# A perceiver block with mixture of experts: another column order for the third norm's rows, and list zeroing moved

## Chip, cores and metric

The kernel runs on one core of a Trainium2 chip. The metric is the device time of one execution in microseconds.

## What is computed

The input x has 16 sequences of 64 rows of 512 columns; the context has 16 x 256 rows of 512. Three sub-layers are added to x one after another:

```python
x = x + xattn(layernorm(x), ctx, mask)          # one head of 512, softmax over 256 context rows
x = x + attn(layernorm(x), w_q, w_k, w_v, w_o)  # 16 heads of 32, 64 rows each
x = x + ffn(layernorm(x))                       # 32 experts of 192, 16 small ones of 128
```

In ffn, logits of a 32 x 512 gate choose four experts per row; their softmax weights, scaled to sum one, weigh silu(x Wg) * (x Wu), which is multiplied by Wd. Expert e also brings in the small expert e // 2, whose output counts 0.05. Everything is float32.

## The kernel before

Rows are worked on in eight tiles of 128 (two sequences). For each tile there are cross attention, then self attention, then the third norm and the choice of experts. Five engines each have their own program, joined by semaphores; the order is written out by hand. TensorE works on the self attention of tile t and the cross attention of tile t+1, and turns the normed rows of tile t-1 for the gate (`xn3T`). VectorE follows with the scores' maxima and sums and with the norms: `norm_stats` gives mean and variance, GpSimd makes the reciprocal root (`power`, L519), and `norm_apply` (L1190) writes the normed rows. `third_norm` writes those of the third norm, `xn3`, in the columns' own order; SyncE stores them into `xn_scratch` in DRAM (L415).

The choice gives each row four experts and, by a running count per expert, a slot in each expert's list. GpSimd scatters pairs of row number and weight into `list_scratch` (L570). That tensor has first to hold an "empty" entry everywhere: SyncE writes 276 KB of them from an SBUF tile `empty` (L406), and GpSimd waits for that (`list_zeroed`) after its norm of tile 0 and ahead of its loop over the tiles. Each tile's scatter waits for that of the tile before. At the start SyncE loads the first inputs, then wq, wk, wv, the gate, the second tile, and wo as soon as TensorE has turned wq out of the buffer that wo is loaded into.

Then come 32 experts, in pairs. An expert's list is loaded (L456), its rows are gathered from `xn_scratch` by an indirect DMA (L596), 208 at most: 128 and 80. TensorE turns them (`turn_rows`, L883 for the 128, L884 for the 80) in four chunks of 128 columns each. A transpose loads the rows as weights (PEld) and moves the identity through (PE): 128 or 80 columns. The expert's weights are read from DRAM so that partition p holds the four input rows 4p to 4p+3; chunk c of the rows is therefore columns c, c+4, c+8, ...: a read with a stride of four elements. ScalarE and VectorE split rows and weights into a high and a low part (`rows_hi`, `gu_hi`, `rows_lo`, `gu_lo`), and TensorE sums three products each: gate and up (`gate_up`, L909), down (`down`, L947, a second block only if an expert has more than 128 rows), and, once per pair, the small expert's gate and up (`pair_gate_up`, L921). Results are added into the output by indirect DMA (L609). TensorE's order is

```python
turn_rows(x.ahead(1)); gate_up(x); down(x.ahead(-1)); if x.first_of_pair: pair_gate_up(x)
```

ScalarE and VectorE go rows and weights of x+1, activation of x, the small expert's activation if x is the first of a pair. Rows beyond 208 of an expert go to a loop after the experts (`block_c`), here of one turn. DMAs are issued by SyncE in order, those with an index by GpSimd.

The transposes of the 512 columns of the gate weights (`turn_gate`) give `gateT`, against which the turned third norm is multiplied (`logits`, L711).

Of the kernel before, what the change touches and what calls it, by code (L numbers as in the profile page):

```python
# [23 lines left out]
P = 128  # L24
CREDIT = 2
DMA = 16
CAP = 208
# [21 lines left out]
def perceiver_moe(nc, x, ctx_in, mask, w_q, w_k, w_v, w_o, gate_w, Wg, Wu, Wd, cWg, cWu, cWd, out):  # L49
    B, S, D = x.shape  # L50
    M = ctx_in.shape[1]
    E, _, FI = Wg.shape
    CI = cWg.shape[2]
    NC = D // P
# [12 lines left out]
    CAP2 = CAP - P  # L67
# [14 lines left out]
    with ExitStack() as stack:  # L82
        def sb(name, shape, dt=F32):
            return stack.enter_context(nc.sbuf_tensor(name, shape, dt))

        def sem(name):
            return stack.enter_context(nc.semaphore(name))
# [11 lines left out]
        tp = [tpair[:, 0, :], tpair[:, 1, :]]  # L99
# [7 lines left out]
        ident = sb("ident", [P, P])  # L107
# [22 lines left out]
        xn3 = sb("xn3", [P, 2, D])  # L130
# [11 lines left out]
        x2 = sb("x2", [P, 2, D])  # L142
# [41 lines left out]
        sig = {n: sem(n) for n in names}  # L184
# [23 lines left out]
        stage_g = sb("stage_g", [E, D])  # L208
# [15 lines left out]
        xg = [ctx_sb[:, n, 0:2, :] for n in range(2)]  # L224
# [5 lines left out]
        rows_ps = tpair[:, :, :].rearrange("p a b -> p (a b)").rearrange("p (c n) -> p c n", c=NC)  # L230
# [56 lines left out]
        def fill_of(t, name, mode):  # L287

            k = START[mode] + ORDER[mode].index(name)
            before = (t - 1) * (len(ORDER["loop"]) // 2) if mode == "loop" else 0  # L290
            return k % 2, before + k // 2
# [77 lines left out]
        def chunks(ap, n):  # L369
            return ap.rearrange("p (c n) -> p c n", n=n)  # L370

        @block.sync
        def _(sp):
# [15 lines left out]
            def load_w(name, w):  # L389
                for c in range(NC):  # L390
                    sp.dma_start(stage_w[name][c], w[c * P:(c + 1) * P, :]).then_inc(w_loaded[name], DMA)
# [10 lines left out]
            b, m = fill_of(0, "wq3", "cross")  # L402
            sp.wait_ge(tp_full[b], m + 1)
            load_w("wo", w_o)
            sp.wait_ge(lists_empty, 1)
            sp.dma_start(list_dram.rearrange("(p n) o -> p (n o)", p=P),  # L406
                         empty[:, :, :].rearrange("p n two -> p (n two)")).then_inc(list_zeroed, DMA)

# [262 lines left out]
        def _(pe):  # L671
# [4 lines left out]
            def fill(t, name, mode, parts, *after):  # L676

                b, m = fill_of(t, name, mode)
                if not (isinstance(m, int) and m == 0):
                    pe.wait_ge(tp_copied[b], m)  # L680
                for s, v in after:
                    pe.wait_ge(s, v)
                for dst, src, size in parts(tp[b]):
                    last = nc.tensor.transpose(dst, src, ident[0:size, 0:size])  # L684
                last.then_inc(tp_full[b], 1)
# [8 lines left out]
            def turn_gate():  # L694
                pe.wait_ge(w_loaded["gate"], DMA)
                for half in range(2):
                    fill(0, f"gate{half}", "cross", lambda b: [
                        (b[:, j * E:(j + 1) * E], stage_g[:, (half * 2 + j) * P:(half * 2 + j + 1) * P], E)
                        for j in range(2)])

            def turn_ctx(t, y, mode, *chunk):
# [120 lines left out]
            readout(0, zero, "cross")  # L822
            turn_w("wv", 0, 1, 2, 3)
            turn_gate()
            turn_w("wo", 0, 1, 2, 3)

# [51 lines left out]
            def turn_rows(x):  # L878

                pe.wait_ge(gathered[x.par], (x.half + 1) * (2 * DMA))  # L880
                pe.wait_ge(sg["xlo_done"], x.e + CREDIT)
                for c in range(NC):
                    nc.tensor.transpose(rows_ps[:, c, 0:P], xg[x.par][:, 0, c::NC], ident[:, :])  # L883
                    last = nc.tensor.transpose(rows_ps[:, c, P:CAP], xg[x.par][0:CAP2, 1, c::NC],  # L884
                                               ident[0:CAP2, 0:CAP2])
                last.then_inc(sg["xT_full"], 1)

# [61 lines left out]

            pe.wait_ge(counted, 1)  # L950
            turn_rows(Expert(0, 0))

            def step(x):
                if x.ahead(1) is not None:
                    turn_rows(x.ahead(1))
                gate_up(x)
                if x.ahead(-1) is not None:
                    down(x.ahead(-1))
                if x.first_of_pair:
                    pair_gate_up(x)  # L960
# [5 lines left out]
            def block_c(k):  # L966
                pe.wait_ge(sv["c_gathered"], (k + 1) * DMA)
                for c in range(NC):
                    last = nc.tensor.transpose(tp[0][:, c * P:(c + 1) * P], xg[0][:, 0, c::NC], ident[:, :])
                last.then_inc(sv["c_xT_full"], 1)  # L970
                pe.wait_ge(sv["c_xT_done"], k + 1)
                pe.wait_ge(sv["c_w_loaded"], (k + 1) * (8 * DMA))
                for j in range(3):
                    for s in range(1 if j == 1 else 2):
                        for c in range(NC):
                            o = 2 * P if j else s * P
                            lhsT = raw_gu[0][:, c, o:o + P] if j < 2 else raw_c[:, s, c, :]
                            last = nc.tensor.matmul(g_bank[j][:, s * P:(s + 1) * P], lhsT, xn1T[:, c, :],
                                                    start=(c == 0), stop=(c == NC - 1))
                last.then_inc(sv["c_gu_done"], 1)  # L980
                pe.wait_ge(sv["c_mul_done"], k + 1)
                for j in range(3):
                    rhs = raw_d[0][:, j, :] if j < 2 else raw_cd
                    last = nc.tensor.matmul(y_bank[0][:, :], act_a[:, j, 0:P], rhs, start=(j == 0), stop=(j == 2))
                last.then_inc(sv["c_y_full"], 1)

            overflow(pe, block_c)

        @block.scalar
# [176 lines left out]
        def _(dve):  # L1166
# [21 lines left out]
            def norm_apply(col, src, dst, n, t):  # L1188
                dve.wait_ge(sig[f"{n}_rstd"], t + 1 + CREDIT)
                v.tensor_scalar(dst, src, mv[:, col, 0:1], rstd[:, col:col + 1], ALU.subtract,  # L1190
                                ALU.mult).then_inc(sig[f"{n}_done"], 1)
# [78 lines left out]

            def third_norm(z):
                dve.wait_ge(xn_stored[z.par], (z.half + CREDIT) * DMA)
                norm_apply(2, x2[:, z.par, :], xn3[:, z.par, :], "ln3", z.t)

            def gate_max(z):
                dve.wait_ge(sig["logit_done"], z.t + 1 + CREDIT)
# [43 lines left out]
            def step(x, mode):  # L1320
                t, y, z, w = x.t, x.ahead(1), x.ahead(-1), x.ahead(-2)
                if mode != "first":
                    residual2(z)
                    third_norm(z)
# [49 lines left out]
            residual2(end)  # L1374
            rows_of_lists(end.ahead(-1))
            third_norm(end)
            gate_max(end)
            choose(end)
# [11 lines left out]
            for n in range(2):  # L1390
                for part in range(2):
                    for rows in (aT, aTc):

                        last = v.tensor_copy(rows[n][part][:, :, CAP:2 * P],
                                             chunks(zrow[:, 0:2 * (2 * P - CAP)], 2 * P - CAP))
# [145 lines left out]
```

## Time and profile before

| | us |
|---|---|
| median of 3 runs (lowest, highest) | 630.1 (628.65, 635.03) |
| the profiled execution, its time | 630.23 |
| its span, first to last instruction | 628.2 |
| TensorE matmuls busy | 563.3 |
| TensorE weight loads busy | 486.8 |
| VectorE busy | 408.2 |
| ScalarE busy | 292.8 |
| GpSimd busy | 256.0 |

The profile is of one execution; its engines are PE (matmuls), PEld (weight loads, which overlap with matmuls), DVE (VectorE), ACT (ScalarE), POOL (GpSimd), SP (SyncE). The mean granted clock of TensorE was 0.965 of full speed. Stages: loads and first tile to some 35 us, tiles to 228, last tile and lists to 288, experts to 588, overflow block to the end.

### The profile page before, as it was taken

The numbers are of one execution on the slowest core, as the hardware profiler recorded it, in microseconds if no ns is written. First come the engines' busy times: TensorE is split into PE (matmuls) and PEld (weight loads), VectorE is DVE, ScalarE is ACT, GpSimd is POOL, SyncE is SP. The second block draws the span as 40 slices with busy tenths as digits, with TensorE's granted clock in tenths as the row PEclk, the third lists the DMA queues.
The fourth block names the chain that finished last, engine by engine and source line by source line (L and its number), as shares of the span: only waits on it lengthen the run. The fifth ranks groups of instructions, "written<-read, shape, count | busy, mean of one in ns | idle before, by whom it ended". The sixth has DMA issues, their size and how long they took to land.

```text
span 628.2 us, 13891 instructions
## 1 busy us (share of the span) xinstructions
PE 563.3 (90%) x4734; PEld 486.8 (77%) x4735; DVE 408.2 (65%) x817; ACT 292.8 (47%) x487; POOL 256.0 (41%) x211
## 2 busy tenths in 40 slices
PE   4799999999999985049999999999999999999972
PEld 3586876868778574049999999999999999999961
DVE  2435566668666665857778657856887678875631
ACT  1332423333333221136766655846677576674510
POOL 5000012123021322351667475655665655765342
PEclk9999999999999998559999999999999999999987
DMA  9901230303201001655997999779888799887452
GB/s 244 276 11 35 87 120 3 121 18 103 88 31 52 2 35 38 181 167 146 240 258 183 222 225 255 177 182 250 236 202 225 173 256 255 206 223 177 96 128 27
DMA packets 94961, 93.54 MB, mean 149 GB/s; under 512 B 30590, under 2 KB 64382, under 8 KB 94929
## 3 DMA queue, kind: packets, MB, share of 16 engines
q1 hardware_dynamic: 81232, 76.26, 42.3%
q0 software_dynamic: 13696, 16.85, 14.2%
q8 instruction: 20, 0.33, 0.2%
q14 instruction: 13, 0.10, 0.1%
HBM read 85.66 MB, written 18.40 MB: 166 GB/s over the span
## 4 chain that ended last, share of the span: by engine, by line
PE 77%; DMA 5%; DVE 5%; issue 4%; ACT 4%; POOL 2%; SPq 1%; ACTq 0%; DVEq 0%; POOLq 0%
PE bank L947 12%; PE bank L909 11%; PE bank L742 9%; PE tpair L684 6%; PE bank L711 6%; PE bank L921 5%; PE pair L921 5%; PE pair L909 5%; PE bank L772 4%; PE bank L725 2%; PE tpair L883 2%; PE bank L734 2%; PE pair L761 2%; PE bank L791 1%; DMA probs_buf<-in_L_attn_w_o_dram 1%
## 5 line engine op out<-in xcount | busy, mean ns | idle before, releaser
L609 POOL DMA_INDIRECT out_dram<-ctx_sb,back x64 | 129.8, 2028 | 111.3 <-issue 52.3
L596 POOL DMA_INDIRECT ctx_sb<-xn_scratch,idx x64 | 69.3, 1083 | 34.0 <-issue 25.8
L519 POOL TENSOR_TENSOR rstd<-vare,neghalf 128x1 f32<-128x1 f32 x24 | 13.4, 560 | 159.1 <-DVE vare L1186 158.8
L909 PE MATMUL bank<-xT_hi,gu_hi 128*128 128x208 f32 x256 | 72.9, 285 | 2.6 <-DVE probs_buf L1442 2.6
L909 PE MATMUL bank<-xT_hi,gu_lo 128*128 128x208 f32 x256 | 70.6, 276 | 0.0
L909 PE MATMUL bank<-xT_lo,gu_hi 128*128 128x208 f32 x256 | 70.6, 276 | 0.0
L570 POOL DMA_INDIRECT list_scratch<-entry,slot x32 | 32.9, 1028 | 49.7 <-issue 23.3
L909 PEld LDWEIGHTS bank<-xT_hi,gu_hi 128*128 128x128 f32 x256 | 49.9, 195 | 3.3 <-DVE probs_buf L1442 2.6
L883 PE MATMUL tpair<-ident,ctx_sb 128*128 128x128 f32 x128 | 32.9, 319 | 20.0 <-DMA ctx_sb<-xn_scratch,idx 20.0
L909 PEld LDWEIGHTS bank<-xT_lo,gu_hi 128*128 128x128 f32 x256 | 49.6, 194 | 0.0
L909 PEld LDWEIGHTS bank<-xT_hi,gu_lo 128*128 128x128 f32 x256 | 49.6, 194 | 0.0
L883 PEld LDWEIGHTS tpair<-ident,ctx_sb 128*128 128x128 f32 x128 | 26.7, 209 | 21.2 <-issue 16.9
L1426 DVE TENSOR_TENSOR dn_lo<-wvT,dn_hi 128x1024 fp32r<-128x1024 f32 x32 | 39.1, 1222 | 4.5 <-ACT cdn_hi L1119 4.3
L1426 DVE TENSOR_TENSOR gu_lo<-wqT,gu_hi 128x1536 fp32r<-128x1536 f32 x16 | 28.1, 1759 | 19.6 <-ACT cgu_hi L1092 19.4
L947 PE MATMUL bank<-dn_hi,aT_hi 128*128 128x512 f32 x98 | 39.0, 398 | 1.1 <-DVE aT_lo L1426 1.1
L1109 ACT ACTIVATE probs_buf<-pair 128x416 f32<-128x416 f32 x16 | 8.3, 518 | 66.5 <-PE bank L921 66.5
L1426 DVE TENSOR_TENSOR xT_lo<-tpair,xT_hi 128x832 fp32r<-128x832 f32 x32 | 32.6, 1019 | 9.1 <-ACT xT_hi L1085 9.1
L947 PE MATMUL bank<-dn_lo,aT_hi 128*128 128x512 f32 x98 | 38.4, 392 | 0.0
L1451 DVE SCALAR_TENSOR_TENSOR probs_buf<-probs_buf,bank 128x416 f32<-128x416 f32 x16 | 9.4, 587 | 43.7 <-ACT probs_buf L1109 43.7
L1085 ACT CAST xT_hi<-tpair 128x832 fp32r<-128x832 f32 x32 | 27.2, 850 | 20.3 <-PE tpair L884 20.0
L909 PE MATMUL pair<-xT_hi,gu_hi 128*128 128x208 f32 x128 | 35.1, 274 | 0.0
L909 PE MATMUL pair<-xT_hi,gu_lo 128*128 128x208 f32 x128 | 35.1, 274 | 0.0
(226 smaller groups left out, 1571.9 us busy)
## 6 DMA issues: line engine op xcount, KB each, us to landing
wvT<-in_L_ffn_Wd_dram SPq DMA_DIRECT2D x33, 256.0 KB, 4.8
wvT<-in_L_ffn_Wd_dram SPq DMA_DIRECT2D x66, 128.0 KB, 5.7
ctx_sb<-in_ctx_dram SPq DMA_DIRECT2D x8, 1024.0 KB, 5.2
wqT<-in_L_ffn_Wg_dram SPq DMA_DIRECT2D x17, 384.0 KB, 3.8
wqT<-in_L_ffn_Wu_dram SPq DMA_DIRECT2D x17, 384.0 KB, 4.2
wkT<-in_L_ffn_Wg_dram SPq DMA_DIRECT2D x16, 384.0 KB
wkT<-in_L_ffn_Wu_dram SPq DMA_DIRECT2D x16, 384.0 KB
woT<-in_L_ffn_cWg_dram SPq DMA_DIRECT2D x17, 256.0 KB, 4.8
```

The costliest lines, as they stand in the source:

```text
L570: nc.gpsimd.indirect_dma_start(list_dram, bass.IndirectOffsetOnAxis(ap=slot[:, x.par, k:k + 1], axis=0), entry[:, x.par, k, :], None).then ...
L596: return nc.gpsimd.indirect_dma_start(dst, None, xn_dram, bass.IndirectOffsetOnAxis(ap=at, axis=0), bounds_check=B * S - 1, oob_is_err=False)
L609: return nc.gpsimd.indirect_dma_start(of, bass.IndirectOffsetOnAxis(ap=at, axis=0), src, None, bounds_check=B * S - 1, oob_is_err=False, c ...
L684: last = nc.tensor.transpose(dst, src, ident[0:size, 0:size])
L711: last = nc.tensor.matmul(dst, lhsT[:, c, :], rhs[:, c, :], start=(c == 0), stop=(c == NC - 1))
L742: last = nc.tensor.matmul(dst[:, ec * P:(ec + 1) * P], wT[w][:, dc, ec * P:(ec + 1) * P], xn2T[:, dc, :], start=(dc == 0), stop=(dc == NC ...
L883: nc.tensor.transpose(rows_ps[:, c, 0:P], xg[x.par][:, 0, c::NC], ident[:, :])
L909: last = nc.tensor.matmul(dst, lhsT(pw, c), xT[px][:, c, x.par, :], start=(c == 0 and n == 0), stop=(c == NC - 1 and n == 2))
L921: last = nc.tensor.matmul(pair_bank[s], cw[pw][:, s, c, :], xT[px][:, c, :, :].rearrange("p a n -> p (a n)"), start=(c == 0 and n == 0), s ...
L947: last = nc.tensor.matmul(y_bank[blk][:, :], lhsT, rhs, start=(n == 0), stop=(n == len(terms) - 1))
L1085: copy(xT[0][:, :, x.par, :], rows_ps[:, :, 0:CAP]).then_inc(sg["xhi_done"], 1)
L1426: return v.tensor_tensor(dst_of(parts[1]), src, plain(dst_of(parts[0])), ALU.subtract)
```

## The change

The third norm reads its source so that columns of the same remainder by four come together and writes them side by side; so `xn3` and `xn_scratch` hold the columns in that order. `turn_rows` and `block_c` then transpose neighbouring columns. The gate weights are transposed with a stride of four to fit. Separately, the filling of the lists on SyncE waits for x1 of tile 0.

```diff
--- before.py
+++ after.py
@@ -403,6 +403,7 @@
             sp.wait_ge(tp_full[b], m + 1)
             load_w("wo", w_o)
             sp.wait_ge(lists_empty, 1)
+            sp.wait_ge(sig["x1_done"], 1 + CREDIT)
             sp.dma_start(list_dram.rearrange("(p n) o -> p (n o)", p=P),
                          empty[:, :, :].rearrange("p n two -> p (n two)")).then_inc(list_zeroed, DMA)
 
@@ -695,7 +696,7 @@
                 pe.wait_ge(w_loaded["gate"], DMA)
                 for half in range(2):
                     fill(0, f"gate{half}", "cross", lambda b: [
-                        (b[:, j * E:(j + 1) * E], stage_g[:, (half * 2 + j) * P:(half * 2 + j + 1) * P], E)
+                        (b[:, j * E:(j + 1) * E], stage_g[:, half * 2 + j::NC], E)
                         for j in range(2)])
 
             def turn_ctx(t, y, mode, *chunk):
@@ -880,8 +881,8 @@
                 pe.wait_ge(gathered[x.par], (x.half + 1) * (2 * DMA))
                 pe.wait_ge(sg["xlo_done"], x.e + CREDIT)
                 for c in range(NC):
-                    nc.tensor.transpose(rows_ps[:, c, 0:P], xg[x.par][:, 0, c::NC], ident[:, :])
-                    last = nc.tensor.transpose(rows_ps[:, c, P:CAP], xg[x.par][0:CAP2, 1, c::NC],
+                    nc.tensor.transpose(rows_ps[:, c, 0:P], xg[x.par][:, 0, c * P:(c + 1) * P], ident[:, :])
+                    last = nc.tensor.transpose(rows_ps[:, c, P:CAP], xg[x.par][0:CAP2, 1, c * P:(c + 1) * P],
                                                ident[0:CAP2, 0:CAP2])
                 last.then_inc(sg["xT_full"], 1)
 
@@ -966,7 +967,7 @@
             def block_c(k):
                 pe.wait_ge(sv["c_gathered"], (k + 1) * DMA)
                 for c in range(NC):
-                    last = nc.tensor.transpose(tp[0][:, c * P:(c + 1) * P], xg[0][:, 0, c::NC], ident[:, :])
+                    last = nc.tensor.transpose(tp[0][:, c * P:(c + 1) * P], xg[0][:, 0, c * P:(c + 1) * P], ident[:, :])
                 last.then_inc(sv["c_xT_full"], 1)
                 pe.wait_ge(sv["c_xT_done"], k + 1)
                 pe.wait_ge(sv["c_w_loaded"], (k + 1) * (8 * DMA))
@@ -1270,7 +1271,7 @@
 
             def third_norm(z):
                 dve.wait_ge(xn_stored[z.par], (z.half + CREDIT) * DMA)
-                norm_apply(2, x2[:, z.par, :], xn3[:, z.par, :], "ln3", z.t)
+                norm_apply(2, x2[:, z.par, :].rearrange("p (n c) -> p c n", c=NC), chunks(xn3[:, z.par, :], P), "ln3", z.t)
 
             def gate_max(z):
                 dve.wait_ge(sig["logit_done"], z.t + 1 + CREDIT)
```

## Rows read from the trace of the kernel before

**Rows 1.** Busy time by stretch: start:end, length, each engine's busy time, clock, DMA share, GB/s
```profile
287.80:588.00 300.20, 297.62 (x2022) 281.03 (x2021) 222.24 (x296) 198.40 (x300) 179.94 (x114) 1.00 0.84 213
```

**Rows 2.** Chain of waits, 304 to 317 us: start, length, what
```profile
306.68 0.11 PE tpair L883
...
307.60 2.70 PE bank L909 x24
...
311.64 3.70 PE bank L947 x16
...
316.25 0.81 PE bank L909 x7
```

**Rows 3.** TensorE's waits, 275 to 600 us: total, times, longest
```profile
PE bank L909 <- DVE probs_buf L1442: 2.6, 5, 0.6
```

**Rows 4.** Instructions in order of time from 326.5 us: start, length, what
```profile
326.63 0.24 PE L884 MATMUL tpair<-ident,ctx_sb 80*128 80x80 f32 x1
326.63 0.21 PEld L883 LDWEIGHTS tpair<-ident,ctx_sb 128*128 128x128 f32 x1
...
326.87 0.24 PE L884 MATMUL tpair<-ident,ctx_sb 80*128 80x80 f32 x1
326.87 0.21 PEld L883 LDWEIGHTS tpair<-ident,ctx_sb 128*128 128x128 f32 x1
```

**Rows 5.** The first expert's transposes in order of time, and the stretch's clock (0.50)
```profile
271.56 0.20 PEld L883 LDWEIGHTS tpair<-ident,ctx_sb 128*128 128x128 f32 x1 [16.77 <-issue]
...
271.66 0.22 PEld L884 LDWEIGHTS tpair<-ident,ctx_sb 80*128 80x128 f32 x1
...
271.99 0.42 PE L883 MATMUL tpair<-ident,ctx_sb 128*128 128x128 f32 x1
...
272.33 0.42 PE L883 MATMUL tpair<-ident,ctx_sb 128*128 128x128 f32 x1
...
271.00:272.00 1.00, 0.41 (x3) 0.44 (x4) 1.00 (x2) 0.00 (x0) 1.00 (x1) 0.50 0.03 0
```

**Rows 6.** Weight loads of the gate's transposes, in order of time
```profile
28.53 0.20 PEld L684 LDWEIGHTS tpair<-ident,stage_g 32*128 32x128 f32 x2 [0.49 <-issue]
```

**Rows 7.** Matmuls that transpose normed rows, in order of time, 62 to 65 us
```profile
63.84 0.60 PE L684 MATMUL tpair<-ident,xn 128*128 128x128 f32 x4
```

**Rows 8.** Chain of waits, 425 to 445 us, where it leaves TensorE and comes back
```profile
433.95 0.02 issue
...
442.14 2.93 PE bank L909 x24
```

**Rows 9.** VectorE's operations by form (busy, mean ns), and two instructions of one tile
```profile
L1190 DVE TENSOR_SCALAR xn<-x,mv,rstd 128x512 f32<-128x512 f32 x8 | 4.4, 547 | 5.2 <-POOL rstd L519 5.2
...
L1294 DVE TENSOR_REDUCE sel<-hot 128x32 bf16<-128x128 f32 x8 | 3.0, 377 | 0.3
...
L1476 DVE TENSOR_SCALAR ctx_sb<-bank,back 128x512 f32<-128x512 f32 x29 | 21.6, 745 | 0.0
...
195.07 0.55 DVE L1190 TENSOR_SCALAR xn<-x,mv,rstd 128x512 f32<-128x512 f32 x1 [0.74 <-POOL rstd L519]
...
197.54 0.60 PE L684 MATMUL tpair<-ident,xn 128*128 128x128 f32 x4
```

**Rows 10.** The last slots on VectorE; the scatter's DMA in the chain of waits
```profile
256.97 0.17 DVE L1317 CAST slot<-slotf 128x4 int32<-128x4 f32 x1
...
251.53 5.86 DMA list_scratch<-entry,slot
```

**Rows 11.** The start: a wait of TensorE, a DMA, an issue and a norm on GpSimd
```profile
PE tpair L684 <- DMA probs_buf<-in_L_attn_w_o_dram: 0.4, 1, 0.4
...
list_scratch<-empty SPq DMA_DIRECT2D x1, 276.0 KB, 8.6
...
26.70 0.38 SPq L382 DMA_DIRECT2D ctx_sb<-in_ctx_dram  x1
...
34.32 0.55 POOL L519 TENSOR_TENSOR rstd<-vare,neghalf 128x1 f32<-128x1 f32 x1 [5.74 <-DVE vare L1186]
```

## The prediction

> **What bounds the kernel now.** I first cut the span where the chain of waits changes character and asked for each engine's busy time in each stretch. In the experts, 287.8 to 588 us, TensorE is busy for 297.6 of 300.2 us [rows 1]; in the attention tiles, 35 to 228 us, it is nearly so. Between them and at the end it is not: there the lists are built and fetched, and one overflow block runs. So a change pays if it shortens TensorE's work in the two long stretches, or a link of the serial chain in the others.
>
> Next I read the chain over one pair of experts [rows 2]. It stays on TensorE: the transposes of the gathered rows (L883, L884), gate and up (L909), down (L947), the small experts (L921). The eight transposes of an expert take 306.68 to 307.60, 0.92 us. Of the 32 experts, not all are like that: five times TensorE waits for VectorE before L909, 2.6 us together [rows 3].
>
> **The transposes, before and after.** Half of them move 128 columns, half 80. What paces them? In single records at the full clock two matmuls of L884 start at 326.63 and 326.87, and two loads of L883 at the same moments: a pair of one long and one short transpose takes 0.24 us, each of its two loads 0.12 [rows 4]. Are these 208 moved columns or two loads? The first expert shows it, as the clock is at its lower level there (0.50, 1.2 GHz): two matmuls of L883 start at 271.99 and 272.33, so 208 columns take 0.34 [rows 5]. At 2.4 GHz that is 0.17 (0.105 for the 128, 0.065 for the 80). The measured 0.24 is more, so the moved columns don't set it, and the loads are the reason. They read every fourth element. In that first expert the first two loads, with nothing ahead of them, start at 271.56 and 271.66: a strided load holds the next one up for 0.10 us even when nothing else does.
>
> A load of neighbouring columns for a transpose: the gate weights' transposes have 128 columns and move only 32, so the load shows bare. Two loads take 0.20 us [rows 6], one alone lasts 0.14 as everywhere among these, so the second starts 0.06 after the first. Those loads have 32 rows instead of 128 or 80. With full rows the nearest case is L684 on the normed rows: four matmuls in 0.60 us, the last 0.27, a step of 0.11 [rows 7]. That step is what 128 moved columns need (0.105), so it says only that the load is no slower than that.
>
> So after the change a pair takes between 0.17 (moved columns) and 0.22 (two steps of 0.11). Saved per expert: 4 x (0.24 - 0.17) = 0.28 at best, 4 x 0.02 = 0.08 at worst. I take 0.23, near the best end, because the 0.06 step is the only row in which a load of neighbouring columns is not hidden; a little is held back since the first load of L909 follows the last short matmul and needs its own 0.11.
>
> The Trainium skill speaks to both ends. Advanced Engine Details and Errata, section SBUF Cachelines, says that an engine keeps full speed only if successive accesses fall in one 16-byte line, and the stride here is exactly 16 bytes. By that rule the loads get faster; the bare steps of 0.10 against 0.06 agree. TensorE: Matmul & The Clock Gate, section LDWEIGHTS, gives a load as its columns divided by 1.2 ns, whatever the rows: 107 ns for 128 columns. By that figure a pair would take 0.214 and the transposes would bring an estimated 2.1 us instead of 4.6. The 0.06 step disagrees with it.
>
> **How many experts hand it on.** The order on TensorE between the end of a pair's L921 and the gate and up of the next pair is: transposes, L909, down, transposes, L909. Both transposes of a pair lie in that segment. Beside it runs a chain on ScalarE and VectorE that begins at the same end of L921. Where it decides it goes from 433.95 to 442.14, 8.19 us [rows 8]. TensorE's own segment takes 316.25 - 306.68 = 9.57 us when down has two blocks (L947 x16, 3.70 us) [rows 2]; with one block half of that falls away, 7.7 are left, and TensorE waits. In the first kind 1.4 us of spare time is left, so 2 x 0.23 = 0.46 is gained in full and the chain stays covered. In the second kind TensorE arrives 0.46 earlier and waits 0.46 longer: nothing. There are 15 such boundaries; five wait [rows 3], ten do not. Sum: 10 x 2 x 0.23 = 4.6 us; by the ends 10 x 2 x 0.28 = 5.6 and 10 x 2 x 0.08 = 1.6. The first two experts' transposes run at the lower clock, where moved columns already set the pace: nothing. The overflow block has four transposes: nothing.
>
> **The third norm.** It runs eight times, 0.547 us each [rows 9], now reads with a stride of 16 bytes and writes neighbours. Bounds: nothing added; or four times L1294's 0.377 us, a reduction of 128 elements that reads with a stride of 128 bytes, 1.51 us. I take 0.75, L1476, the same operation on the same number of elements at the pace of a source in PSUM, the row it is nearest to: added 0.2, between 0 and 0.96. In the tiles this is hidden: the norm that starts at 195.07 ends at 195.62, and TensorE turns its result at 197.54, when the q projection is issued: 1.9 us of cover [rows 9]. If it were gone, each of seven tiles would pay the excess.
>
> After the last tile it lies in a serial stretch: norm, logits, choice, the last slots, which are done at 257.14 [rows 10]. But the last lists' DMAs may not begin before those of the tile before have landed; GpSimd waits for the DMA that started at 251.53 and took 5.86 us, to 257.39. So 0.25 us is covered: cost 0 at 0.2, 0.7 at 0.96. The same norm's store releases the experts' first weight loads on SyncE, which share the DMA engines with those lists. They move by the same 0.2: I cost that at nothing and leave 0.5 either way.
>
> **Gate weights.** Four transposes with a strided load, 0.06 longer each at the most by the steps above, 0.2 us in all, in front of a wait of 0.4 for the output weights [rows 11]. Nothing, as long as that wait is there. Writing and reading the rows in the new order changes no size of a DMA.
>
> **Zeroing later.** Before, SyncE issues the 276 KB right behind the four loads of the output weights, and they land after 8.6 us; TensorE waits 0.4 us for the last of those weights [rows 11]. After, SyncE waits for x1 of tile 0, which exists at 26.70 (it issues the next context there now), sends the zeros, and the next context's load comes behind. Nothing else is behind that wait: the next thing on SyncE waits for the same x1. The context is wanted a tile later. GpSimd waits for the zeros before its norm at 34.32; sent at 26.7 with the same 8.6 us they land at 35.3 at worst, a delay of 1.0 of a norm whose result TensorE turns only behind the q and k projections. If the zeros' traffic was interleaved with the weights, these now land earlier, and TensorE can use 0.4 of it; if the queue keeps its order, nothing. I take 0.2.
>
> **Sum.** -4.6 - 0.2 = -4.8 us: span 628.2 to 623.4, the profiled execution 630.23 to 625.4. The median of the runs shown, 630.1, is 0.1 below that execution, so 625.3.
>
> **The rivals.**
> (a) Full-row loads of neighbouring columns keep the step of 0.11 of [rows 7]; the 0.06 belongs to 32 rows. Then 1.6 us, and with the zeroing 628.3. For it: no full-row load goes faster anywhere. Against it: the bare loads of [rows 6] have as many columns. Chance 0.17.
> (b) A shorter TensorE stage meets something else: the DMA engines are 84% busy in the experts, GpSimd 60%. Half the gain goes into new waits before L883: 627.6. Against it: no expert after the second waits for its rows now. Chance 0.08.
> (c) The waits are no fixed 8.19 us, since part of that chain also starts earlier, and all 32 experts gain: 32 x 0.23 = 7.4, with the zeroing 622.5. Chance 0.07.
> (d) Slower than before: the third norm's strided read on VectorE. Its excess over 0.25 us is paid once in the last tile, that over 1.9 us in seven tiles more. With x us added the time is 625.3 + (x - 0.25) + 7 (x - 1.9); that passes 630.1 at x = 2.3, a norm of 2.8 us, five times the present one, where the nearest rows stop at 1.51. Near 631. Chance 0.03.
> Together with my forecast, 0.62 (624.2 to 626.5), 0.03 is left for what I do not see.
>
> **How the numbers follow.** The likeliest case gives 625.3. The range runs from 623.2, which leaves out most of (c), to 630.0, which takes in (a) and (b) with a norm at its dear end. The three runs before spread over 6.4 us, so about 1%, 6.3 us, is what can be told from no change. Faster by over 1% means below 623.8: (c) and the lower edge of my own case, 0.20. Slower by over 1%: 0.03. Within: 0.77.
>
> **What would show it.** Loads of L883 and L884 near 0.14 instead of 0.21; a pair 0.17 to 0.19 us; an expert's transposes 0.69 us instead of 0.92; the waits before L909 grown from 2.6 to about 4.5 us; L1190 on x2 between 0.55 and 1.5; TensorE's wait for the output weights at 0 to 0.4. I am wrong if the pair stays at 0.22 or above, if L883 gets waits for its rows, or if the stretch from 228 to 288 us grows by more than half a microsecond.

## The result and the profile after

The median fell from 630.86 to 627.31 us, 20 runs each taken side by side. The ratio is 0.9937, with a 95% interval of 0.9919 to 0.9955: 4.0 us less, with 2.8 to 5.1 in the interval. The ratio comes from the fast runs alone (18 of the 20 after), so it is not the quotient of these two medians, which lie 3.55 us apart. 625.3 had been forecast from 630.1, a ratio of 0.9924, with a range from 623.2 to 630.0; the result lies in it and within 1% of the time before.

TensorE's chain over a pair of experts, from the start of one pair's transposes to the second gate and up (compare [rows 2]); columns are start, length, what:

```profile
308.26 0.11 PE tpair L884
...
308.99 2.71 PE bank L910 x24
...
313.04 3.69 PE bank L948 x16
316.74 0.11 PE tpair L884
316.85 0.07 PE tpair L885
316.92 0.11 PE tpair L884
317.03 0.07 PE tpair L885
...
317.47 2.71 PE bank L910 x24
```

The line numbers are one higher than before. A pair of long and short transposes now takes 0.18 us and an expert's eight 317.47 - 316.74 = 0.73 us, where [rows 2] give 0.92. Before, the first of an expert's four pairs took less than the others, 0.19 us and not 0.24, as its long transpose took 0.11 and not 0.16:

```profile
306.68 0.11 PE tpair L883
306.79 0.08 PE tpair L884
306.87 0.16 PE tpair L883
```

The next pair's first transposes in single records, with the loads (compare [rows 4]):

```profile
327.87 0.23 PE L885 MATMUL tpair<-ident,ctx_sb 80*128 80x80 f32 x1
327.87 0.14 PEld L884 LDWEIGHTS tpair<-ident,ctx_sb 128*128 128x128 f32 x1
327.94 0.27 PE L884 MATMUL tpair<-ident,ctx_sb 128*128 128x128 f32 x1
327.94 0.14 PEld L885 LDWEIGHTS tpair<-ident,ctx_sb 80*128 80x128 f32 x1
```

The load of L885 begins 0.07 us after that of L884, with full rows: the step of 0.11 of [rows 7] was no limit of the load. The bare step at the first expert, with nothing ahead of the loads and the clock at 0.50 as in [rows 5], says the same:

```profile
271.86 0.18 PEld L884 LDWEIGHTS tpair<-ident,ctx_sb 128*128 128x128 f32 x1 [15.72 <-issue]
271.92 0.22 PEld L885 LDWEIGHTS tpair<-ident,ctx_sb 80*128 80x128 f32 x1
```

It is 0.06 us, where the strided loads of [rows 5] are 0.10 apart. So the loads no longer hold anything up, and the pace of 0.11 and 0.07 is that of the moved columns: half of the 0.21 and 0.13 us that they take at the lower clock. Next TensorE's waits in the experts (columns as [rows 3]), and the chain at a boundary that waits (compare [rows 8]):

```profile
PE bank L910 <- DVE probs_buf L1443: 4.4, 5, 1.0
```

```profile
433.41 0.02 issue
433.43 0.53 ACT probs_buf L1110
...
433.98 0.60 DVE probs_buf L1452
...
435.89 1.03 ACT gu_hi L1090
...
437.17 1.05 ACT cgu_hi L1093
...
438.25 1.08 DVE gu_lo L1427
...
439.92 1.22 DVE cgu_lo L1427
...
441.60 2.93 PE bank L910 x24
```

The number of waits is still five, and their sum grew by 1.8 us. The boundary itself takes 441.60 - 433.41 = 8.19 us, exactly as in [rows 8]: what TensorE saved there it waits. One link of that chain did get shorter (`gu_hi`, 1.03 us instead of 1.21), but the next one, `cgu_hi`, starts 3.76 us after the boundary in both profiles, so that brought nothing. A boundary without a wait runs in the chain from 306.68 to 316.25 before, 9.57 us, and from 308.26 to 317.47 now, 9.21; all ten of that kind lose 0.36 to 0.40, and the five that wait keep their length to 0.01. Over the whole stretch from the end of the first pair's L922 (289.32) to the load of the overflow block's list (590.08) it is 300.76 us, against 304.40 before: 3.64 less.

The third norm on VectorE by form (compare [rows 9]), and the two things that the last tile's scatter waits for (compare [rows 10]):

```profile
L1191 DVE TENSOR_SCALAR xn<-x,mv,rstd 128x512 f32<-128x512 f32 x8 | 6.0, 746 | 5.2 <-POOL rstd L520 5.2
```

```profile
258.31 0.17 DVE L1318 CAST slot<-slotf 128x4 int32<-128x4 f32 x1
```

```profile
252.79 5.71 DMA list_scratch<-entry,slot
```

The norm takes 0.746 us, 0.2 more. The last slots are ready at 258.48 and the DMA has landed at 258.50, so nothing is paid, but of the 0.25 us of cover only 0.02 is left. The change took the smaller part of it: counted from the start of that DMA the slots are ready after 5.69 us instead of 5.61, and the DMA itself was 0.15 shorter in this profile. From the last tile's second q projection to the end of the first pair's L921 or L922 it is 63.3 us before and 63.6 after, and 63.6 in x2 below, which keeps the old norm; so the stretch ahead of the experts did not grow by anything that these profiles can tell.

The start: issues on SyncE, the zeros' DMA with its time to landing, and a wait of TensorE (compare [rows 11]):

```profile
28.38 0.34 SPq L407 DMA_DIRECT2D list_scratch<-empty  x1
28.77 0.43 SPq L382 DMA_DIRECT2D ctx_sb<-in_ctx_dram  x1
```

```profile
list_scratch<-empty SPq DMA_DIRECT2D x1, 276.0 KB, 2.3
```

```profile
PE tpair L685 <- DMA xn<-in_L_attn_w_k_dram: 2.9, 1, 2.9
```

The zeros are sent late and land after 2.3 us instead of 8.6, well before GpSimd's norm that waits for them (35.55 here), and the wait for the output weights is gone. The four transposes of the gate weights, now strided, take 0.82 us instead of 0.70. The wait for wk, whose loads are issued before anything that the change touches, took 2.9 us here and 1.0 in the profile before. It moved the whole first part of this profile by 1.2 us, which is most of why the two spans (628.2 and 626.3) differ by less than the medians. The wk wait is different from profile to profile, those of the runs below included: 0.7 to 3.5 us in the five with the early filling, 1.0 to 3.4 in the five with the late one. It says nothing about the change.

### The profile page after: what moved, and what is told of

It is laid out like the page before. It is cut to its first block, busy times and chain, and to the rows that moved or that the text cites. A ratio compares the mean times of both kernels' runs of the same rounds, so it can differ in the third digit from the quotient of the medians.

```text
span 626.3 us, 13892 instructions
## 1 busy us (share of the span) xinstructions
PE 557.9 (89%) x4734; PEld 480.2 (77%) x4735; DVE 409.5 (65%) x817; ACT 293.2 (47%) x487; POOL 253.1 (40%) x211
## 4 chain that ended last, share of the span: by engine, by line
PE 77%; DVE 5%; DMA 5%; issue 4%; ACT 4%; POOL 2%; SPq 1%; ACTq 0%; DVEq 0%; POOLq 0%
PE bank L948 12%; PE bank L910 11%; PE bank L743 9%; PE tpair L685 6%; PE bank L712 6%; PE bank L922 5%; PE pair L922 5%; PE pair L910 5%; PE bank L773 4%; PE bank L735 2%; DMA xn<-in_L_attn_w_k_dram 2%; PE pair L762 2%; PE bank L726 2%; PE tpair L884 2%; PE bank L792 1%
## 5 line engine op out<-in xcount | busy, mean ns | idle before, releaser
L610 POOL DMA_INDIRECT out_dram<-ctx_sb,back x64 | 124.7, 1949 | 111.3 <-DMA out_dram<-ctx_sb,back 56.5
L597 POOL DMA_INDIRECT ctx_sb<-xn_scratch,idx x64 | 72.3, 1130 | 34.2 <-issue 25.1
L910 PE MATMUL bank<-xT_hi,gu_hi 128*128 128x208 f32 x256 | 73.2, 286 | 4.4 <-DVE probs_buf L1443 4.4
L910 PE MATMUL bank<-xT_hi,gu_lo 128*128 128x208 f32 x256 | 70.8, 277 | 0.0
L910 PE MATMUL bank<-xT_lo,gu_hi 128*128 128x208 f32 x256 | 70.8, 276 | 0.0
L910 PEld LDWEIGHTS bank<-xT_hi,gu_hi 128*128 128x128 f32 x256 | 49.8, 194 | 5.4 <-DVE probs_buf L1443 4.3
L910 PEld LDWEIGHTS bank<-xT_hi,gu_lo 128*128 128x128 f32 x256 | 49.8, 195 | 0.0
L910 PEld LDWEIGHTS bank<-xT_lo,gu_hi 128*128 128x128 f32 x256 | 49.8, 195 | 0.0
L884 PE MATMUL tpair<-ident,ctx_sb 128*128 128x128 f32 x128 | 27.7, 283 | 19.8 <-DMA ctx_sb<-xn_scratch,idx 19.8
L910 PE MATMUL pair<-xT_hi,gu_hi 128*128 128x208 f32 x128 | 35.1, 274 | 0.0
L910 PE MATMUL pair<-xT_lo,gu_hi 128*128 128x208 f32 x128 | 35.1, 274 | 0.0
L910 PE MATMUL pair<-xT_hi,gu_lo 128*128 128x208 f32 x128 | 35.1, 274 | 0.0
```

What stands on the lines that cost most here:

```text
L597: return nc.gpsimd.indirect_dma_start(dst, None, xn_dram, bass.IndirectOffsetOnAxis(ap=at, axis=0), bounds_check=B * S - 1, oob_is_err=False)
L610: return nc.gpsimd.indirect_dma_start(of, bass.IndirectOffsetOnAxis(ap=at, axis=0), src, None, bounds_check=B * S - 1, oob_is_err=False, c ...
L884: nc.tensor.transpose(rows_ps[:, c, 0:P], xg[x.par][:, 0, c * P:(c + 1) * P], ident[:, :])
L910: last = nc.tensor.matmul(dst, lhsT(pw, c), xT[px][:, c, x.par, :], start=(c == 0 and n == 0), stop=(c == NC - 1 and n == 2))
```

## The experiments

Ratios are to the kernel before, taken in runs on the same chip; "stretch" is the one just defined, from the end of the first pair's L921 or L922 to the load of the overflow block's list.

**x1_layout_only.** The new column order without the later filling:

```diff
-            sp.wait_ge(sig["x1_done"], 1 + CREDIT)
```

> The new column order with its neighbouring transposes and the norm that reads with a stride, but the lists filled where they were before. My theory: the experts' stage carries the whole change, since of 15 pair boundaries ten hand on 2 x 0.19 us (transposes of one expert 0.92 to 0.73 us in the changed kernel's trace), so 3.8 us less than the kernel before, ratio 0.994. Rival (the later filling brings a share of its own): the time stays 0.5 to 1 us above that of the changed kernel, ratio 0.995 to 0.996.

Measured: ratio 0.995 (0.9923 to 0.9977), 627.89 us against 631.37. The stretch is 301.1 us. That is as in the changed kernel, with 0.4 us more at one boundary, where TensorE waited for gathered rows. The layout alone carries most of the change; 0.9937 and 0.995 are closer than the intervals can tell apart. In its profile TensorE waits 1.0 us for the output weights.

**x2_zero_only.** The kernel before plus that one line.

> Only the filling of the lists is moved behind x1 of tile 0; the columns are as before. My theory: TensorE's 0.4 us wait for the output weights shrinks to 0.2 or less, everything else as before: 0.2 us less, ratio 0.999 to 1.000. Rival (the filling had slowed the start's loads): 1 us less or more, ratio 0.998, and the weights land 0.7 us earlier.

Measured: ratio 0.9994 (0.997 to 1.0019), 630.61 us. The stretch is 304.4 us, that of the kernel before. TensorE doesn't wait for the output weights. Of the five profiles with the early filling, three have that wait (0.4 us before, 1.0 in x1, 1.4 in y1), and in the other two wk was over 3 us late, so that TensorE came later for the output weights. Of the five with the late filling none has it. x4 below compares best with the kernel before, as wk was 1.0 us late in both: it turns the output weights at 29.56 without a wait, the kernel before at 29.71 after one of 0.4. So the wait does go, but the times can't resolve what that is worth. What the later filling brings lies between a loss of 1.2 us and a gain of 1.9.

**x3_early_before and x4_early_after.** These ask whether the five waiting boundaries really swallow their share. On ScalarE the high parts of the next pair's weights are made ahead of the small activation, and the low parts on VectorE likewise; x3 edits the kernel before, x4 the changed one:

```diff
                 if x.ahead(1) is not None:
                     rows_hi(x.ahead(1))
-                    gu_hi(x.ahead(1))
+                    if x.first_of_pair:
+                        gu_hi(x.ahead(1))
...
                 if x.first_of_pair:
+                    if x.ahead(2) is not None:
+                        gu_hi(x.ahead(2))
                     pair_silu(x)
```

> The kernel before with the split of the next pair's weights (its first expert's gate and up, and the small expert's) put ahead of the pair's small activation on ScalarE and VectorE. My theory: the 8.2 us chain beside TensorE falls to some 5, so the five waits before gate and up, 2.6 us together, go: 2.6 us less, ratio 0.996. Rival (the weights have not landed by then, or VectorE gets late with the small activation): the waits move to another place and the time is the same or longer.

> The changed kernel with the same move. My theory: the neighbouring transposes now pay at all 15 boundaries and not at ten, so the distance to x3_early_before is 30 x 0.19 = 5.7 us instead of 3.8, and to the changed kernel 4.4 us, the sum of its five waits; against the kernel before 8 us, ratio 0.987. Rival (the saving at the five waiting boundaries is lost to something other than that chain): the distance to x3_early_before stays at 3.8 us.

Measured: x3 0.9942 (0.9916 to 0.9967), 626.48 us; x4 0.9861 (0.9829 to 0.9893), 622.11 us. In both TensorE's wait before gate and up is gone, and TensorE waits for nothing else in the experts after the second. VectorE in x4, at the first pair's boundary, in order of time:

```profile
287.27 1.76 DVE L1430 TENSOR_TENSOR gu_lo<-wqT,gu_hi 128x1536 fp32r<-128x1536 f32 x1
288.95 1.22 DVE L1430 TENSOR_TENSOR cgu_lo<-woT,cgu_hi 128x1024 fp32r<-128x1024 f32 x1
290.08 0.58 DVE L1455 SCALAR_TENSOR_TENSOR probs_buf<-probs_buf,bank 128x416 f32<-128x416 f32 x1
```

The weights are now split before the small activation's product (L1455) and not behind it. The stretches are 299.84 us (x3) and 294.67 (x4), 5.2 apart, against 3.64 between the kernels without the move. The ratios are 5.1 us apart, against 4.0, but with some 2.6 us either way they couldn't tell 5.7 from 3.8; the stretches can. Here are a boundary with one block and one with two, in the chain of x3 (first fence) and of x4 (second), each from the end of the pair's last L921 or L922 to the second start of L909 or L910:

```profile
288.06 2.27 PE bank L921 x12
...
298.07 2.70 PE bank L909 x24
...
306.24 2.26 PE bank L921 x12
...
318.07 2.70 PE bank L909 x24
```

```profile
285.44 2.27 PE bank L922 x12
...
295.11 2.71 PE bank L910 x24
...
303.29 2.26 PE bank L922 x12
...
314.76 2.71 PE bank L910 x24
```

One block: 298.07 - 290.33 = 7.74 against 295.11 - 287.71 = 7.40. Two blocks: 9.57 against 9.21. With the chain out of the way both kinds hand on their 0.35, and 15 x 0.35 is 5.3. That is my theory's reading; the rival, a distance of 3.8, falls. The move itself brought more than I had expected: 4.6 us in the stretch of x3 for 2.6, and 6.1 in that of x4 for 4.4. The five boundaries of x4 account for some 4.2 (8.2 to 8.3 us become 7.40). Another 1.1 is a cost of waiting that I had not counted: behind a wait the gate and up takes 2.93 us in the chain (at 441.60 above) and without one 2.71, as its first matmul then begins while the last transpose still runs. And behind the last pair's L922 x4 takes 17.74 us to the overflow block's list and the changed kernel 19.71, of which that boundary and its gate and up are 1.1. What the other 0.9 there is stays open.

**y1_turn_only.** Only the transposes of the kernel before read neighbours, so the experts multiply shuffled columns and the output is not the right one:

```diff
-xg[x.par][:, 0, c::NC]
+xg[x.par][:, 0, c * P:(c + 1) * P]
```

> The kernel before with neighbouring columns in the gathered rows' transposes alone; the third norm, the stored rows, the gate weights and the filling of the lists stay, so rows and weights of an expert no longer match and the experts' part is computed with shuffled columns. My theory: norm and gate weights cost nothing, so this is as fast as x1_layout_only: ratio 0.994 to 0.995, ten boundaries of 9.2 us instead of 9.57, the waiting ones unchanged. Rival (the dearer norm is paid in the last tile): 0.2 us below x1_layout_only, too small for the times, and seen only as a shorter way from the last norm to the first gather.

Measured: ratio 0.9939 (0.9892 to 0.9986). The pace of the transposes is that of the changed kernel:

```profile
325.25 0.11 PE tpair L883
325.36 0.07 PE tpair L884
325.43 0.11 PE tpair L883
...
325.98 2.71 PE bank L909 x24
```

Its stretch is 300.7 us, that of the changed kernel, with ten boundaries of 9.2 us and the waiting ones unchanged. So in the experts the transposes' source is the whole gain; norm and gate weights cost nothing that the times can show, within the 3 us of this interval. The rival's 0.2 us could not be read: on the way from the last norm to the last slots TensorE's four transposes took 0.63 us here, at the full clock (1.00), and 1.08 before, at 0.50.

**y2_turn_stride2.** The same, but with every second column:

```diff
-xg[x.par][:, 0, c::NC]
+xg[x.par][:, 0, c // 2 * 2 * P + c % 2:(c // 2 + 1) * 2 * P:2]
```

> The kernel before with every second column in those transposes (a stride of 8 bytes instead of 16), columns again shuffled against the weights. By the rule of the Trainium skill (two hits in a 16-byte line keep full speed) a pair takes 0.18 us, as with neighbours. Rival (any stride slows the load): 0.24 us, as before, or something between. The time follows: about 3.7 us less, or none.

The line's loads and matmuls, min, median, max in ns, here and (second fence) in the changed kernel, then y2's chain:

```profile
L883 PEld LDWEIGHTS tpair<-ident,ctx_sb x128: 193/208/227, 276.3 to 586.1; 128*128 128x128 f32 x128
```

```profile
L884 PEld LDWEIGHTS tpair<-ident,ctx_sb x128: 138/142/230, 271.9 to 577.3; 128*128 128x128 f32 x128
```

```profile
312.70 0.16 PE tpair L883
312.86 0.08 PE tpair L884
312.94 0.16 PE tpair L883
```

208 ns and 0.24 us a pair, the same as with a stride of four (211 ns): the rival holds. The stretch is 305.0 us, 0.8 of it at one boundary where gathered rows came late, so it is as long as before. The one timed run, 635.62 us, says little beside that.

**y3_norm_more2 and y4_norm_more4.** The changed kernel with the third norm's operation two or four times more, to weigh the cover that I had claimed for it:

```diff
+                for _ in range(2):
+                    link(v.tensor_scalar(chunks(xn3[:, z.par, :], P), x2[:, z.par, :].rearrange("p (n c) -> p c n", c=NC),
+                                         mv[:, 2, 0:1], rstd[:, 2:3], ALU.subtract, ALU.mult))
```

> The changed kernel with the third norm's operation done three times instead of once, same result: some 1.6 us more on VectorE in each of eight tiles. My theory: the 1.9 us of cover in the tiles hide it there, and the last tile pays what exceeds the 0.25 us: 1.4 to 1.6 us more than the changed kernel. Rival (the cover is not real, as VectorE is itself near the bound in a tile): each of seven tiles pays some 1 us or more, 7 to 12 us together.

> The same with the operation five times: some 3.2 us more in each tile. My theory: 3.2 exceeds the cover of 1.9 us, with the 0.2 of the change itself by 1.5 us, in seven tiles, and the last pays 3: 13 us more than the changed kernel. Rival (a tile has more slack than TensorE's turn of the norm shows, as other work could move up): 3 to 6 us.

Measured: 1.0011 (0.9972 to 1.005) and 1.0176 (1.0077 to 1.0275), some 4.7 and 15 us above the changed kernel by the difference of the ratios, with 2.7 and 6 us either way. Counted in the profiles from the first tile's q projection to the end of the first pair's L922 it is 3.7 and 16.9. y4 is nearer to my 13 than to the rival's 3 to 6; y3 is more than twice my 1.5 and below the rival's 7. TensorE's waits in the tiles of y4:

```profile
PE tpair L685 <- DVE xn L1191: 8.6, 6, 1.5
PE tpair L685 <- ACT xn2T L1002: 1.6, 6, 0.3
PE bank L773 <- DVE slot L1322: 0.6, 2, 0.4
```

In y3 there are hardly any such waits (0.2 us), yet from the first tile's q projection to the output projection that ends the seventh (219.79 - 37.04, against 216.74 - 35.59) it needs 1.6 us more, 0.27 per tile. With y4 the same distance is 11.3 us. On to the eighth tile's output projection y3 needs another 0.4, and from there to the end of the first pair 1.7. So the cover is real but shorter than 1.9: with 1.8 us added to the norm as it was before (three operations end 2.32 us after they begin, instead of 0.55) tiles begin to pay, 0.27 each, so it is some 1.5. y4 gives 1.4 in the same way: its five operations end 3.9 us after they begin, so 3.3 are added, and 1.9 is paid per tile. VectorE ahead of the scores in one tile, in the kernel before (first fence) and in y3:

```profile
204.58 0.69 DVE L1336 TENSOR_REDUCE smax<-pair 128x8 f32<-128x512 f32 x1 [0.90 <-PE pair L761]
```

```profile
208.88 0.69 DVE L1341 TENSOR_REDUCE smax<-pair 128x8 f32<-128x512 f32 x1
```

In y3 there is no idle time left ahead of them, neither these 0.9 us nor 0.79 ahead of the slots: the work behind the norm reached the scores late before TensorE missed the normed rows.

## Why the prediction held, and where it was off

- **What paces the transposes: right.** It is the moved columns now, 0.18 per pair (0.17 forecast); the loads had held them back. A load takes 142 ns of record instead of 211.
- **Saved per expert: 0.19 us, 0.23 forecast.** This term was sized too near its best end, which took a saving of 0.07 four times. In the kernel before only three of an expert's four pairs take 0.24, and they save 0.06 each; the first takes 0.19 and saves 0.01.
- **Ten boundaries of fifteen: right.** 10 x 0.36 = 3.6 us, and 3.64 is what the stretch lost; the five others kept their length and waited 1.8 us longer. x3 and x4 show that it is the chain on ScalarE and VectorE that takes the saving there: with it out of the way all 15 boundaries hand on some 0.35. The product was forecast at 4.6, between 1.6 and 5.6; the microsecond that it is too high is the share per expert, above.
- **The third norm: right in size (0.2 added) and in cost (nothing that shows).** The last tile's slots came 0.08 us later, out of 0.25 of cover. The norm's cover in the tiles is 1.5 us, not 1.9: I had looked only at who reads the norm's result, not at what is queued behind it on VectorE.
- **The later filling: 0.2 forecast, not resolved.** The wait that it was to shorten was absent in all five profiles with it, which agrees with the step but not with any size.
- **Rival (a)**, a full-row load of neighbours that keeps 0.11 us, is refuted by the step of 0.07; with it the Trainium skill's 107 ns for 128 columns (TensorE: Matmul & The Clock Gate, section LDWEIGHTS) does not hold for these transposes. **(b)** and **(c)**: TensorE has no wait for rows in the changed kernel's experts after the second (x1 has 0.5 us of it, and so has y2 with its strided loads), and the 8.19 us did not move. **(d)** exists as a mechanism, as y4 shows, and starts far above what the change adds.

## What to carry to other kernels

When an operand is read with a stride, look at the distance between successive weight loads, not at their length, and compare it with what the moved columns need; a bare pair of each, at an idle start or with few moved columns, gives both numbers. Then count only the places where the engine's work is the later of two chains: here a third of them gave nothing until work that was ready earlier was put ahead of work that had to wait. The two together brought more (x4, 1.4% below the kernel before) than the change did. A wait costs more than its own length, too: here 0.22 us more, as the work behind it no longer overlaps with the work ahead. The cover of a step is what every instruction queued behind it can spare, and not only its reader.

## What the runs showed of the chip that I had not expected

- A stride of 8 bytes costs a transpose's weight load as much as one of 16 (208 and 211 ns of record, 0.24 us a pair, against 142 and 0.18 for neighbours). The Trainium skill (Advanced Engine Details and Errata, section SBUF Cachelines) asks for “at least two hits on a cacheline to absorb SRAM access latency”, with lines of 16 bytes. A stride of 8 bytes gives two hits, and for these loads the runs show that they are not enough.
- VectorE's scalar operation in float32 from SBUF slows by the same amount for a source with a stride of 16 bytes (0.547 to 0.746 us) as for one in PSUM (0.745 in [rows 9]).
